# A masked linear layer with a gated LoRA branch: the start-up stage goes through a list scheduler, and token casts and squares change engines

## The chip, the cores and the metric

One Trainium2 chip, all 8 cores. Each core runs the same program on its own 2048 of the 16384 tokens. The metric is the device time of the slowest core in microseconds, the median over several executions.

## The reference, cut to what matters

```python
xn = layernorm(x)                                   # x: 16384 tokens x 4096, no affine part
block_mask = mask.reshape(128, 32, 128, 32).sum(axis=(1, 3)) > 0
s = xn @ (weight * repeat(block_mask, 32, 32)).T    # 4096 x 4096
y = xn @ W_base.T + b_base
z = einsum('bth,erh->bter', xn, lora_A[active])     # 4 experts, rank 8
contribs = einsum('bter,eor->bteo', z, lora_B[active]) * 2.0
logits = (xn @ router_W.T + router_b)[..., active]
alpha = softmax(log(domain_prior[active] + 1e-12) + logits)
g = silu(y + einsum('bteo,bte->bto', contribs, alpha))
out = x + s * g
```

## The kernel before, in words

All operands lie in DRAM in a layout made on the host, features on partitions. A core's tokens are four blocks (t = 0 to 3) of 512 tokens; a block is 16 pieces of 128 x 1024 fp32 (512 KB, two of the 32 contraction chunks). The 4096 output features are 32 weight tiles (i) of 128. For each tile and block there are two groups of 32 accumulating matmuls of 128x128 by 128x512 (`main_group`, L433, the matmul in L437): Y (the base weight `wbp`, with one matmul more for the LoRA branch, L451) and S (the masked weight `wp` times mask). The results are combined by VectorE, ScalarE (Silu) and POOL (`y_evict` L459, `s_evict` L479), and POOL stores them.

**Weights.** A weight tile comes in four quarters of 512 KB. Base quarters are cast to bf16 on ScalarE (`wb_quarter`, L395). The mask is summed over 32 columns on VectorE (`mk_quarter`, L404), then over 32 rows by one matmul (`mk_mm`, L412) and made 0/1 (L416); VectorE multiplies the masked quarter by it (`wm_mult`, L429). Three buffers `wt` hold the bf16 tiles in turn.

**Tokens.** `chunk_pair` (L323) loads a piece, casts it to bf16 on ScalarE into `xn` (L329), squares it (even pieces from bf16 on VectorE into `sqb`, L334; odd ones from fp32 on POOL into a part of `rbc`, L339), and adds both up over the features with matmuls against ones (L344 and L353, four a piece). `stats_finish` (L360) turns the sums into the negative mean and the reciprocal deviation `rbc` and centres the 16 pieces in place (L378). `z_mm` (L549) gives z and the routing logits of a block, 32 matmuls with 36 weight columns; `alpha_a` and `alpha_b` do the softmax, with eight small fp32 matmuls each (L568, L612), and put z times alpha into `zw` (L618). `lora_prep` (L493) selects the active experts' rows with small matmuls (L508, L516, L537).

**Staging.** Every fp32 piece goes through a slot of 512 KB (`load`, L262), handed out in turn: twelve slots at first, of which eight lie in the part of `xn` that block 3 will fill, and four from the point on where block 3 is loaded (L672). All loads are issued by SP, in the order in which `load` is called. A load waits for the last reader of its slot. Dependencies go by resource names: the slots are named `st0`, `st1` and so on, and a selection tile of the routing is also named `st4` (L295 to L299).

**Order.** Each engine runs its instructions in the order in which the builder's functions are called. For the first two weight tiles that order is written out by hand (L627 to L707): block 0's statistics, Y0t0, S0t0, Y1t0 (tile, block), block 1's statistics, the LoRA and routing selection, then pieces of blocks 2 and 3 between groups of tile 0 and 1. From L717 on a loop runs: for each tile the four Y groups (with loads, casts and mask sums of the next tile), then the four S groups (with loads and products of the next tile's masked weight; `mk_mm` of the next tile stands behind the first of them, L743). For tile 1 the Y groups have been done in the start-up stage, so the loop begins with S1t0.

`Builder.op` (L94) works out the waits of an instruction at once, as semaphore counts; `_mkop` (L76) gives the counts.

Of the kernel before, what the change touches and what calls it, by code (L numbers as in the profile page):

```python
# [25 lines left out]
class Ev:  # L26
    __slots__ = ("sem", "count")

    def __init__(self, sem, count=None):
        self.sem = sem  # L30
        self.count = count


# [17 lines left out]
class Builder:
    ENGS = ("sync", "tensor", "vector", "scalar", "gpsimd")
    ENG_SEM = {"tensor": "pe", "vector": "dve", "scalar": "act",
               "gpsimd": "pool"}
# [17 lines left out]

    def ev_at(self, semname, count):
        return Ev(self.sem(semname), count)

    def _mkop(self, eng, fn, wl, inc, tag):  # L76
        if eng == "tensor":
            wl = [w for w in wl if w.sem != "pe"]
        if inc is not None:
# [12 lines left out]
        return ev

    def op(self, eng, fn, reads=(), writes=(), waits=(), inc=None, tag=""):  # L94
        if inc is None and eng in ("vector", "scalar", "gpsimd"):
            inc = (self.ENG_SEM[eng], 1)
        reads = [self.r(x) if isinstance(x, str) else x for x in reads]
        writes = [self.r(x) if isinstance(x, str) else x for x in writes]
        wl = list(waits)
        for rs in reads:  # L100
            if rs.last_w is not None:
                wl.append(rs.last_w)
# [757 lines left out]
```

How the kernel before makes its waits and increments, by code:

```python
        def run(eng):  # L758
            hw = {}
            own = B.ENG_SEM.get(name)
            for o in B.ops[name]:
                for w in o.waits:
                    if hw.get(w.sem, -1) >= w.count:
                        continue
                    eng.wait_ge(semh[w.sem], w.count)
                    hw[w.sem] = w.count
                if o.fn == "NOP_INC":
                    if name == "tensor":
                        ins = eng.matmul(pb[0][0:1, 0:1], nop[0:1, 0:1],
                                         nop[0:1, 0:1], start=True, stop=True)
                    elif name == "gpsimd":
                        ins = eng.memset(nop[0:1, 0:1], 0.0)
                    elif name == "scalar":
                        ins = eng.copy(nop[0:1, 0:1], nop[0:1, 0:1])
                    else:
                        ins = eng.tensor_copy(nop[0:1, 0:1], nop[0:1, 0:1])
                    ins.then_inc(semh[o.inc[0]], o.inc[1])
                    continue
                if o.fn == "WAIT_ONLY":
                    continue
                ins = o.fn(eng)
                if o.inc is not None:
                    ins.then_inc(semh[o.inc[0]], o.inc[1])
```

## Time and profile before

| | us |
|---|---|
| median of three runs | 2032.52 |
| profiled execution, its time | 2033.65 |
| its span, slowest core | 2032.1 (the others 2022.6 and up) |
| TensorE busy | 1927.2 (95%) |
| VectorE, ScalarE, POOL busy | 570.8, 313.8, 550.0 |
| DMA | 308.57 MB, 152 GB/s on average |

"Busy" of TensorE counts instructions with their pipelined ends, so a busy TensorE need not be at its peak rate; the granted clock stands beside it (1.00 is 2.4 GHz, 0.50 is 1.2 GHz). In the rows further down PE is TensorE, DVE VectorE, ACT ScalarE, SPq the queue of SP. A "piece" is 512 KB.

### The profile page before, as it was taken

To read this page: it belongs to the slowest core of one execution; us is meant where nothing else is said; L and a number is where in the kernel's file an instruction comes from. 1 tells how busy PE (TensorE), PEld (TensorE's weight loads), DVE (VectorE), ACT (ScalarE), POOL (GpSimd) and SP (SyncE) were. 2 spreads that over 40 slices of the span, in tenths; PEclk is the share of its full clock that TensorE was granted. 3 is DMA by queue.
4 is the path that set the end of the run, shared out by engine and by line. 5 is a ranking of instruction groups with operands and counts; after the bars stand their busy time and mean duration, and the time that the engine had idled before them with its cause. 6 is when DMAs were issued, how large, how long until landed. Compare 5 with 4: busy or idle time off the path is not lost.

```text
span 2032.1 us, 23975 instructions; the slowest of 8 cores (2022.6 to 2032.1 us)
## 1 busy us (share of the span) xinstructions
PE 1927.2 (95%) x8876; PEld 861.9 (42%) x8876; DVE 570.8 (28%) x703; ACT 313.8 (15%) x366; POOL 550.0 (27%) x420
## 2 busy tenths in 40 slices
PE   4767888999999999999999999999999999999998
PEld 1232333444444444444444444444444444444443
DVE  3424253222222222222222222222222222222220
ACT  4434311111111111100111111101101111111100
POOL 3304312322222222222222222222322222222222
PEclk9979998999999999999999999999999999999999
DMA  8961436444434555444444445544445444555420
GB/s 253 319 200 54 137 131 219 130 136 162 149 125 152 166 166 166 146 141 130 153 150 132 149 161 166 166 162 146 128 137 162 149 128 151 166 166 166 146 83 26
DMA packets 95028, 308.57 MB, mean 152 GB/s; under 512 B 11584, under 2 KB 11840, under 8 KB 94912
## 3 DMA queue, kind: packets, MB, share of 16 engines
q1 hardware_dynamic: 84240, 273.19, 42.8%
q0 software_dynamic: 10240, 33.56, 4.1%
q8 instruction: 71, 1.16, 0.2%
q14 instruction: 45, 0.37, 0.1%
q10 hardware_dynamic: 432, 0.29, 0.1%
HBM read 273.44 MB, written 33.55 MB: 151 GB/s over the span
## 4 chain that ended last, share of the span: by engine, by line
PE 91%; DMA 3%; DVE 2%; issue 1%; POOL 1%; ACT 1%; ACTq 0%; DVEq 0%; SPq 0%; POOLq 0%
PE pb L437 86%; PE pb L553 1%; PE pb L451 1%; POOL rbc L339 1%; DMA xn<-rt 1%; DMA stg<-x 1%; DVE xn L378 1%; PE pb L353 1%; DMA actv_sb<-actv 0%; DMA stg<-mkp 0%; ACT xn L329 0%; PE pb L344 0%; DVE pooled L404 0%; DVE wt L429 0%; ACT gt L532 0%
## 5 line engine op out<-in xcount | busy, mean ns | idle before, releaser
L437 PE MATMUL pb<-xn,wt 128*128 128x512 bf16 x8192 | 1804.5, 380 | 12.6 <-ACT wt L395 5.5
L437 PEld LDWEIGHTS pb<-xn,wt 128*128 128x128 bf16 x8192 | 799.7, 98 | 988.1 <-issue 39.3
L487 POOL TENSOR_TENSOR xr<-gt,xr 128x512 f32<-128x512 f32 x128 | 253.8, 1983 | 515.0 <-DVE gt L484 515.0
L470 POOL TENSOR_TENSOR gt<-gt,rbc 128x512 f32<-128x512 f32 x128 | 161.9, 1266 | 737.0 <-ACT gt L467 737.0
L464 DVE TENSOR_TENSOR gt<-pb,rbc 128x512 f32<-128x512 f32 x128 | 88.5, 692 | 593.9 <-PE pb L451 593.9
L467 ACT ACTIVATE gt<-gt,cf_sb 128x512 f32<-128x512 f32 x128 | 92.3, 722 | 890.7 <-DVE gt L464 890.6
L484 DVE TENSOR_TENSOR gt<-pb,gt 128x512 f32<-128x512 f32 x128 | 88.2, 689 | 493.4 <-PE pb L437 479.3
L395 ACT CAST wt<-stg 128x1024 bf16<-128x1024 f32 x120 | 123.9, 1033 | 620.1 <-PE pb L437 437.6
L404 DVE TENSOR_REDUCE pooled<-stg 128x32 bf16<-128x1024 int32 x124 | 150.4, 1213 | 30.6 <-DMA stg<-mkp 30.1
L429 DVE TENSOR_TENSOR wt<-stg,msk 128x1024 bf16<-128x1024 f32 x128 | 155.8, 1221 | 0.8 <-DMA stg<-wp 0.6
L490 POOL DMA_DIRECT2D out<-xr x128 | 72.3, 565 | 74.6 <-POOL xr L487 70.8
L416 DVE TENSOR_SCALAR msk<-pb 128x128 bf16<-128x128 f32 x32 | 9.3, 292 | 185.4 <-PE pb L412 185.4
L339 POOL TENSOR_TENSOR rbc<-stg 128x1024 bf16<-128x1024 f32 x17 | 32.9, 1932 | 87.4 <-PE pb L353 67.2
L451 PE MATMUL pb<-zw,lB 128*128 128x512 bf16 x128 | 48.6, 381 | 6.2 <-DVE zw L618 6.2
L344 PE MATMUL pb<-xn,cb_sb 128*128 128x512 bf16 x128 | 41.4, 408 | 13.5 <-ACT xn L329 13.5
L339 POOL TENSOR_TENSOR rbc<-xn 128x1024 bf16<-128x1024 f32 x15 | 29.1, 1938 | 63.7 <-DMA xn<-x 50.3
L334 DVE TENSOR_TENSOR sqb<-xn 128x1024 bf16<-128x1024 bf16 x32 | 27.2, 850 | 64.5 <-ACT xn L329 37.1
L378 DVE TENSOR_TENSOR xn<-xn,nm 128x1024 bf16<-128x1024 bf16 x64 | 40.9, 711 | 0.4
L353 PE MATMUL pb<-rbc,cb_sb 128*128 128x512 bf16 x64 | 20.6, 406 | 17.2 <-POOL rbc L339 17.2
L329 ACT CAST xn<-stg 128x1024 bf16<-128x1024 f32 x33 | 33.5, 1041 | 5.9 <-DMA stg<-x 5.2
L329 ACT CAST xn<-xn 128x1024 bf16<-128x1024 f32 x31 | 31.6, 1042 | 10.8 <-DMA xn<-x 10.6
L553 PE MATMUL pb<-xn,lA 128*36 128x512 bf16 x128 | 30.5, 400 | 0.0
(65 smaller groups left out, 181.8 us busy)
## 6 DMA issues: line engine op xcount, KB each, us to landing
stg<-wp SPq DMA_DIRECT2D x128, 512.0 KB, 4.7
stg<-mkp SPq DMA_DIRECT2D x124, 512.0 KB, 6.9
stg<-wbp SPq DMA_DIRECT2D x120, 512.0 KB, 6.1
xr<-x SPq DMA_DIRECT2D x128, 256.0 KB, 6.6
out<-xr POOLq DMA_DIRECT2D x128, 256.0 KB, 4.3
stg<-x SPq DMA_DIRECT2D x33, 512.0 KB, 6.7
xn<-x SPq DMA_DIRECT2D x31, 512.0 KB, 14.4
xn<-wbp SPq DMA_DIRECT2D x8, 512.0 KB, 17.7
```

Source lines behind the costliest of these rows:

```text
L339: lambda e, s=sq, v=v: e.tensor_tensor(s, v, v, ALU.mult),
L395: lambda e, v=v, q=q, ws=ws: e.copy(wt[ws][:, q * 1024:(q + 1) * 1024], v),
L404: return e.tensor_reduce(pooled[:, q * 32:(q + 1) * 32], v.rearrange("p (r c) -> p r c", c=32), mybir.AxisListType.X, ALU.add)
L429: return e.tensor_tensor(o, i1, i2, ALU.mult)
L437: return e.matmul(pb[bank][:], wt[ws][:, kc * 128:(kc + 1) * 128], xkc(t, kc), start=(kc == 0), stop=(kc == NK - 1 and lora is None and no ...
L451: return e.matmul(pb[bank][:], lB[:, i * 128:(i + 1) * 128], zw[:, t * TB:(t + 1) * TB], start=False, stop=True)
L464: lambda e: e.tensor_mul(g, pb[bank][:], rb),
L467: lambda e: e.activation(g, g, AF.Silu, bias=b_sb[:, i:i + 1], scale=1.0),
L470: lambda e: e.tensor_tensor(g, g, rb, ALU.mult),
L484: lambda e: e.tensor_mul(g, pb[bank][:], g),
L487: lambda e: e.tensor_tensor(xr[k][:], g, xr[k][:], ALU.add),
L490: lambda e: e.dma_start(out=d_out[i, t], in_=xr[k][:]),
```

## The change

1. Instructions are first collected with their dependencies. `order()` then simulates the engines with a table of durations (`COST`, `LEN`) and a simple DMA model (0.524 MB in 1.63 us, one after the other, 1.6 us to land) and fixes each engine's queue for everything up to `cut_here()`, that is, the first two weight tiles. At each step it takes the instruction that can start first, at equal times the one planned first. SP keeps the order of requests. Behind the cut (the loop from S1t0 on) the order is that of the calls. Semaphore counts are given afterwards (`finalize`).
2. Loads are requested ahead (`ask`) in one list, and `pump` turns requests into SP loads as slots are given back (`drop`). The list: `cb`; block 0, with `cf` and `actv` behind its fourth piece; base tile 0; router and lora_A; block 1; base tile 1; lora_B; mask and masked weight of tile 0; two residual pieces; block 2; one residual piece; then, with four slots, block 3, mask and masked weight of tile 1, base and mask of tile 2, and the loop's loads as before. The slots are now named `stg0`, `stg1` and so on.
3. A token piece is cast on VectorE and squared on ScalarE from fp32, even and odd pieces alike; `sqb` and `rbc` still take turns. POOL has no squares.
4. The planned order (which decides at equal times): Y0t0, block 1's statistics, Y0t1, Y1t0, S0t0 and the rest as in the diff. Mask and masked weight of tile 0 come after block 1. z of block 0 comes before Y0t1, and the casts of base tile 2 ahead of Y1t3.
5. z takes 128 weight columns (`lA` widened by zeros) in place of 36; of its 128 result rows 36 are used, as before. lora_B uses other buffers than lora_A.

```diff
-    def _mkop(self, eng, fn, wl, inc, tag):
...
+    COST = {"tensor": 0.216, "vector": 0.2, "scalar": 0.3, "gpsimd": 1.3, "sync": 0.06}
+    LEN = {"xc": 1.04, "sqd": 0.72, "xd": 0.62, "sqa": 1.04, "ctr": 0.71, "nm": 0.7, "msq": 0.65,
...
+    def order(self):
...
+        def est(o):
+            t = clock[o.eng]
+            for d in o.deps:
+                lag = 0.0 if d.eng == o.eng else 0.1
+                t = max(t, end[d.n] + lag)
+            return t
...
+            (t, _), o = best
+            if o.eng == "sync":
+                syncq.popleft()
+            else:
+                near = [p for p in ready[o.eng] if p.n < o.n and est(p) < t + 0.15]
+                if near and o.eng != "tensor":
+                    o = min(near, key=lambda p: p.n)
...
+            if o.inc is not None and o.inc[1] == 16:
+                clock[o.eng] = t + self.COST["sync"]
+                dma = max(dma, t + 0.6) + o.cost
+                end[o.n] = dma + 1.6
...
-        B.op(eng, lambda e, v=v, s=src: e.dma_start(out=v, in_=s),
-             writes=[f"st{k}"], inc=(f"sst{k}", 16), tag=tag)
+            B.op("sync", lambda e, v=v, s=src: e.dma_start(out=v, in_=s),
+                 writes=[f"stg{k}"], inc=(f"sst{k}", 16), tag="_".join(map(str, key)))
...
-        B.op("scalar", lambda e, d=dst, v=v: e.copy(d, v),
-             reads=[st], writes=wr, tag=f"xc{t}j{j}")
+        B.op("vector", lambda e, d=dst, v=v: e.tensor_copy(d, v),
+             reads=[st], writes=wr, tag=f"xd{t}j{j}")
...
-            B.op("vector",
-                 lambda e, s=sq, d=dst: e.tensor_mul(s, d, d),
...
-            B.op("gpsimd",
-                 lambda e, s=sq, v=v: e.tensor_tensor(s, v, v, ALU.mult),
...
+        B.op("scalar", lambda e, s=sq, v=v: e.activation(s, v, AF.Square),
+             reads=[st], writes=[sqn], tag=f"sqa{t}j{j}")
+        drop(k)
...
-                return e.matmul(pb[5][0:36, :], lA[:, kc * 36:(kc + 1) * 36],
-                                xkc(t, kc), start=(kc == 0), stop=(kc == NK - 1))
+        return lambda e: e.matmul(pb[5][:], lA[:, kc * 36:kc * 36 + 128],
+                                  xkc(t, kc), start=(kc == 0), stop=(kc == NK - 1))
...
+    stats(0, range(16))
     plan_select()
+    norm(0)
...
     main_group(0, 0, 0, "Y0t0", more=True)
+    stats(1, range(16))
+    norm(1)
+    z_alpha(0)
...
+    z_alpha(1)
+    main_group(1, 0, 1, "Y0t1", more=True)
     main_group(0, 2, 2, "Y1t0", more=True)
...
+    for q in range(4):
+        wm_mult(0, q, 1)
+    main_group(1, 2, 3, "Y1t1", more=True)
+    close(1, 1, 3)
+    main_group(0, 1, 0, "S0t0")
+    s_evict(0, 0, 0)
+    stats(2, range(16))
+    norm(2)
+    main_group(1, 1, 1, "S0t1")
+    s_evict(0, 1, 1)
+    z_alpha(2)
+    main_group(2, 0, 2, "Y0t2", lora=0)
+    y_evict(0, 2, 2)
+    stats(3, range(16))
+    norm(3)
     main_group(2, 1, 3, "S0t2")
...
     main_group(2, 2, 0, "Y1t2", lora=1)
     y_evict(1, 2, 0)
+    z_alpha(3)
+    main_group(3, 0, 1, "Y0t3", lora=0, last=True)
...
     main_group(3, 1, 2, "S0t3", last=True)
     s_evict(0, 3, 2)
+    for q in range(4):
+        wb_cast(2, q, 1)
+        mk_sum(2, q)
     main_group(3, 2, 3, "Y1t3", lora=1, last=True)
     y_evict(1, 3, 3)
+    B.cut_here()
```

## Rows read from the trace of the kernel before

**Rows 1.** The windows: us, then busy us and instructions by engine, granted clock, DMA share, GB/s
```profile
0.00:10.00 10.00, 0.00 (x0) 0.00 (x0) 1.97 (x3) 0.00 (x0) 0.20 (x4) 1.00 0.69 156
...
20.00:120.00 100.00, 59.53 (x290) 22.69 (x288) 47.11 (x64) 52.29 (x58) 30.62 (x16) 0.86 1.00 316
120.00:200.00 80.00, 65.23 (x274) 26.93 (x274) 25.75 (x45) 27.84 (x34) 22.77 (x16) 0.92 0.23 78
200.00:302.00 102.00, 83.81 (x347) 32.84 (x347) 43.22 (x68) 25.81 (x30) 22.83 (x15) 0.93 0.43 141
...
17.00:42.00 25.00, 17.21 (x63) 5.43 (x64) 8.17 (x9) 15.78 (x16) 13.35 (x7) 1.00 1.00 292
97.00:122.00 25.00, 6.52 (x72) 3.08 (x72) 11.70 (x20) 13.41 (x19) 1.89 (x1) 0.55 1.00 322
600.00:2000.00 1400.00, 1400.00 (x6506) 635.39 (x6504) 366.88 (x421) 164.57 (x196) 386.22 (x300) 1.00 0.46 147
```

**Rows 2.** TensorE's timeline, 262 to 360 us: start, us, instructions [idle before, releaser]
```profile
269.77 7.08 PE L553 MATMUL pb<-xn,lA 128*36 128x512 bf16 x32
277.86 1.02 PE L568 MATMUL pb<-cf_sb,zt 4*128 4x4 f32 x8 [1.01 <-DVE zt L559]
...
286.50 1.03 PE L612 MATMUL pb<-cf_sb,aex 128*32 128x128 f32 x8 [0.55 <-DVE msk L416]
...
301.85 7.07 PE L437 MATMUL pb<-xn,wt 128*128 128x512 bf16 x32
316.41 0.27 PE L412 MATMUL pb<-pooled,cb_sb 128*128 128x128 bf16 x1 [7.49 <-DVE pooled L404]
316.47 30.13 PE L437 MATMUL pb<-xn,wt 128*128 128x512 bf16 x128
```

**Rows 3.** The chain that ended last, its end: start us, us, what
```profile
1997.19 27.64 PE pb L437 x128
```

**Rows 4.** The timelines of SP, ScalarE, VectorE and POOL in the first 85 us
```profile
1.06 2.66 SPq L266 DMA_DIRECT2D stg<-x  x4
13.54 5.18 SPq L266 DMA_DIRECT2D xn<-x  x8
84.31 0.33 SPq L266 DMA_DIRECT2D xn<-rt  x1
...
39.57 1.05 ACT L329 CAST xn<-stg 128x1024 bf16<-128x1024 f32 x1 [0.51 <-DMA stg<-x]
...
22.06 1.62 DVE L334 TENSOR_TENSOR sqb<-xn 128x1024 bf16<-128x1024 bf16 x1 [1.73 <-PE pb L353]
42.26 1.90 DVE L378 TENSOR_TENSOR xn<-xn,nm 128x1024 bf16<-128x1024 bf16 x3
...
21.23 1.89 POOL L339 TENSOR_TENSOR rbc<-stg 128x1024 bf16<-128x1024 f32 x1 [8.62 <-PE pb L353]
```

**Rows 5.** The waits of the SP queue to 330 us: us in total, times, longest us
```profile
SPq L765 <- ACT xn L329: 95.3, 27, 39.8
...
SPq L765 <- DVE st L297: 9.7, 1, 9.7
```

**Rows 6.** Groups by line to 330 us, shapes apart: busy us, mean ns, idle before
```profile
L378 DVE TENSOR_TENSOR xn<-xn,nm 128x1024 bf16<-128x1024 bf16 x64 | 40.9, 711 | 0.4
L329 ACT CAST xn<-stg 128x1024 bf16<-128x1024 f32 x33 | 33.5, 1041 | 5.9 <-DMA stg<-x 5.2
L339 POOL TENSOR_TENSOR rbc<-stg 128x1024 bf16<-128x1024 f32 x17 | 32.9, 1932 | 87.4 <-PE pb L353 67.2 <-DMA stg<-x 20.2
...
L429 DVE TENSOR_TENSOR wt<-stg,msk 128x1024 bf16<-128x1024 f32 x10 | 12.4, 1289 | 0.8 <-DMA stg<-wp 0.6
...
L375 DVE TENSOR_SCALAR rbc<-rbc 128x512 f32<-128x512 f32 x4 | 1.7, 427 | 0.4
```

**Rows 7.** The waits of TensorE to 330 us: us in total, times, longest us
```profile
PE pb L451 <- DVE zw L618: 6.2, 3, 4.3
```

**Rows 8.** The DMA issues of the whole run: count, KB each, median us to landing
```profile
stg<-wp SPq DMA_DIRECT2D x128, 512.0 KB, 4.7
```

More of the change, by code:

```diff
@@ L1 @@
+from collections import deque
 import numpy as np
@@ L23 @@
 SCALING = 2.0
[L26 to L31, printed above, removed]
 class Res:
@@ L94, in op, with _mk @@
-    def op(self, eng, fn, reads=(), writes=(), waits=(), inc=None, tag=""):
+    def _mk(self, eng, fn, deps, inc, tag):
+        cost = self.COST[eng]
+        for c in range(len(tag), 0, -1):
+            if tag[:c] in self.LEN and not tag[c:c + 1].isalpha():
+                cost = self.LEN[tag[:c]]
+                break
+        o = Op(eng, fn, deps, inc, tag, len(self.all), cost)
+        self.all.append(o)
+        return o
+    def op(self, eng, fn, reads=(), writes=(), inc=None, tag="",
+           after=()):
@@ L95, in op @@
         if inc is None and eng in ("vector", "scalar", "gpsimd"):
             inc = (self.ENG_SEM[eng], 1)
[L97 to L99 removed]
+        reads = [self.r(x) for x in reads]
+        writes = [self.r(x) for x in writes]
+        deps = list(after)
         for rs in reads:
[L101 to L102 removed]
+            assert rs.last_w is not None, f"{tag} reads {rs.name}, never written"
+            deps.append(rs.last_w)
@@ L152, in validate @@
         for e in self.ENGS:
             for o in self.ops[e]:
-                for w in o.waits:
-                    assert w.count is not None, \
-                        f"unresolved wait in {e}:{o.tag} (sem {w.sem})"
+                for d in o.deps:
+                    if e == "tensor" and d.sem == "pe":
+                        continue
+                    o.waits.append((d.sem, d.count))
+    def validate(self):
         ptr = {e: 0 for e in self.ENGS}
@@ L179, in validate @@
                     o = self.ops[e][ptr[e]]
-                    bad = [(w.sem, w.count, cnt[w.sem]) for w in o.waits
-                           if cnt[w.sem] < w.count]
+                    bad = [(s, c, cnt[s]) for s, c in o.waits if cnt[s] < c]
                     msg.append(f"{e}@{ptr[e]}/{len(self.ops[e])} "
@@ new lines, in build_program @@
+    plan_consts()
+    x_ask(0)
+    queue.insert(4, (("c", "cf"), d_cf, cf[:]))
+    queue.insert(5, (("c", "act"), d_act, actv[:]))
+    for q in range(4):
+        wb_ask(0, q)
+    la_ask()
+    x_ask(1)
+    for q in range(4):
+        wb_ask(1, q)
+    lb_ask()
+    for q in range(4):
+        mk_ask(0, q)
+    for q in range(4):
+        wm_ask(0, q)
+    xr_ask(0, 0)
+    xr_ask(0, 1)
+    x_ask(2)
+    xr_ask(0, 2)
+    queue.append(("four", None, None))
+    x_ask(3)
+    for q in range(4):
+        mk_ask(1, q)
```

633 lines of the change are left out of this document (364 added, 269 removed).

## The prediction

> **What bounds the kernel now.** I read the windows first. From 600 to 2000 us TensorE is busy all the time at full granted clock while the DMA engines are busy 0.46 of it [rows 1]: there only matmuls count, and the change leaves that loop alone (same loads in the same order, same instructions). Before 302 us it differs: the cores load at 316 GB/s from 20 to 120 us, then at 78 and 141 GB/s, and TensorE is busy for 65.2 of 80 and 83.8 of 102 us, at mean clocks of 0.92 and 0.93 [rows 1]. So the first two weight tiles, with the four token blocks coming in, are the only place with anything to win.
>
> Next the end of that stage, in TensorE's timeline: S1t0, the first group of the loop, begins at 301.85 us; a mask matmul behind it waits 7.49 us for VectorE; the 128 matmuls after it take 30.13 us where the last 128 of the kernel take 27.64 [rows 2, 3]. TensorE ends at 1997.19 + 27.64 = 2024.83 us [rows 3]; the profiled execution took 2033.65 us.
>
> Then why the loading stops. The SP queue is in order, and it waits 95.3 us in all for ScalarE's token casts (the longest 39.8) [rows 5]: a load of block 2 or 3 waits for a slot whose cast is itself queued on ScalarE behind evictions that wait for TensorE. And it waits 9.7 us at once for line 297, which writes `st4`, a selection tile with nothing to do with a load: loading slot 4 also carries the name `st4`. So four token loads are issued from 1.06 us and the next only at 13.54 us [rows 4, 5].
>
> **The change, part by part: the loads.** The slots are renamed, so the loads from the fifth on no longer wait for line 297. By 10 us the core had 156 GB/s x 10 us = 1.56 MB [rows 1]; I leave that as it is and count 316 GB/s from there. Block 0 is 8.39 MB and the constants 0.29 MB: (8.68 - 1.56) / 0.316 = 22.5 us, so it is there at 32.5 us; before, ScalarE met the last piece at 39.57 us [rows 4]. In front of block 1's last byte now stand weight tile 0 (2.10 MB), the router and lora_A (2.62 MB) and block 1 (8.39 MB): 13.11 MB, 41.5 us, so 74.0 us. The mask and the masked weight of tile 0 (4.2 MB) have gone behind it. From there on: Wb tile 1, lora_B, mask and W tile 0 and two residual pieces land by 102 us, block 2 by 129.
>
> From a block's last landing to its first centring before took 42.26 - 39.57 = 2.7 us [rows 4], a cast and two statistics matmuls among it. I keep that: block 1 centres from 76.7 us.
>
> **TensorE's work from 76.7 us to S1t0.** By then block 0's statistics, Y0t0, the lora_A selection, z of block 0 and block 1's statistics are done; they are some 46 us of matmuls spread under the loads. Left are eleven weight groups and three z groups of 32 matmuls, 14 x 6.91 us (27.64 / 4 [rows 3]) = 96.7; two blocks of statistics, 128 matmuls at 6.91/32 = 0.216 us, 27.6; eight lora closes and eight lora_B selections, 16 x 0.216 = 3.4; for three blocks the two batches of eight fp32 instructions of the routing, 3 x (1.02 + 1.03) [rows 2] = 6.2. The sum is 133.9 us. z now loads 128 weight columns where it loaded 36; a z group of 36 took 7.08 us by the timeline and S1t0, of 128, took 7.07 [rows 2], so that costs nothing.
>
> Is that work always there? At 76.7 us z1, Y0t1 and Y1t0 start (Wb tile 1 lands at 81), then lora_B, routing and Y1t1: 32 us, until 109, and the masked weight is there at 102 plus a VectorE multiply of 1.29 us [rows 6]. S0t0, S0t1 and block 2's statistics, 27.6 us, lead to 136.6; block 2 is there at 129, centred from 132. z2, Y0t2 and routing lead to 152; S0t2, Y1t2 and block 3's statistics to 180. Block 3 has only four slots, and its statistics come behind z2 and Y0t2 in the order of preference, so it may stand until 150 us with six pieces taken; the other ten need 10 x 1.66 = 17 us plus a landing of 4.7 us [rows 8], to 172, and centring from 175 on. TensorE has work until 180. So each wait has cover, but with a margin of 4 to 8 us only. For margins that don't hold I add 6 us: the longest wait before for the routing's last product is 4.3 us [rows 7], and two shorter ones like it. S1t0 then begins at 76.7 + 133.9 + 6 = 216.6 us.
>
> **VectorE and ScalarE.** ScalarE's cast (1.04 us a piece [rows 6]) becomes its square of the fp32 piece, taken at the same 1.05; 16 x 1.05 = 17 us a block against 26.6 us of loading. POOL's square (1.93 us, [rows 6]) and VectorE's square go. No row has VectorE's cast of 1024 fp32 columns in SBUF. The nearest is the one-input fp32 instruction on 512 columns, 0.43 us; twice that is 0.85, the two-input multiply of 1024 is 1.29 [rows 6]. So 0.43 to 1.29; I take 0.75, between once and twice the nearest row. With centring (0.71 [rows 6]) that is 1.46 us a piece, under the 1.66 us of a load; at the upper end it is 2.0 and would put 16 x 0.34 = 5 us on each of three blocks, 16 us (1955).
>
> VectorE's 1.62 us square at 22.06, beside a POOL square from 21.23 to 23.12, shows that these two hold each other up [rows 4]. The Trainium skill (SBUF — State Buffer, section Who interferes with whom) says that VectorE's copies and casts in a two-port mode and GpSimd lock each other out for whole instructions. By it the new casts would wait for POOL's eviction work, and POOL's stores for them: six evictions under the token blocks, some 2.5 us each, of which about 5 us a block are slack; an estimate of 4 us more on the total, 1943. I don't add it, since POOL has lost its 32 squares.
>
> **After S1t0.** Before, S1t0 to the end took 2033.65 - 301.85 = 1731.8 us. The 7.49 us wait came because ScalarE's casts of Wb tile 2 stood behind the last eviction; they now stand ahead of Y1t3, so the loads behind them move up by two groups, 14 us. I leave 1 us of it. With it goes the loss of clock after the wait, 30.13 - 27.64 = 2.5 us less some 0.2 of counting: 2.3. So 1731.8 - 7.5 - 2.3 + 1 = 1723.0.
>
> Sum: 216.6 + 1723.0 = 1939.6 us against 2033.65 of the profiled execution. The median shown, 2032.52, lies 1.1 below that: **1938.5 us**.
>
> **Rivals.**
> *A, block 3 stands alone.* If it streams at the 141 GB/s that the core had between 200 and 302 us [rows 1], on the same four slots, 8.39 MB take 59.5 us, with only 27.6 us of matmuls beside them: 32 us more, 1972. For it: four slots, and squares whose buffer waits for TensorE. Against: a slot's turn is 4.7 landing + 1.05 square + 0.33 issue = 6.1 us, four of them 344 GB/s [rows 4, 8]. 0.12.
> *B, the order doesn't fit.* The planner fixes each engine's queue from its own constants; TensorE then waits in order where real landings differ. Before lost 80 - 65.2 + 102 - 83.8 = 33 us between 120 and 302 us, and 7 more behind S1t0 [rows 1, 2]. If the new order loses those 40 in place of my 6, it is 1974. For it: matmuls of several groups are interleaved singly, and each late piece stalls all of them. Against: a constant lag is paid once. 0.12, a quarter of it bad enough to lie within 2%.
> *C, slower: the clock.* From 97 to 122 us, with TensorE busy 6.5 of 25 us, the granted clock was 0.55 on average, so mostly the lower level of 1.2 GHz, and the groups after it were slow; at 17.2 busy of 25 us (17 to 42) it stayed at 1.00 [rows 1]. If the interleaved stage stays at the lower level, 133.9 us of matmuls take 267.8: 2073, slower than before; the point is a mean granted clock under 0.59 from 76.7 us on, where 133.9/0.59 - 133.9 = 93 us eat the gain. Against: that stage is busier than 17 to 42 us was. 0.04. The Trainium skill (TensorE: Matmul & The Clock Gate, section HAM oscillation) says that the throttled state is the default and that short bursts with waits between fall back to it each time; the trace agrees at 97 to 122 us, and not at 17 to 42.
> *D, everything fits.* No waits, none of the 1 us, loads at the 322 GB/s of 97 to 122 us (64.0 us less 2% = 1.2), and at that rate from the start, (316 - 156) x 10 us = 1.6 MB or 5 us: 1939.6 - 6 - 1 - 1.2 - 5 = 1926. For it: twelve loads go out at once where four did. 0.04.
> *My forecast*, 1925 to 1955: 0.68.
>
> **Range and chances.** 1925 to 1980 us holds the forecast, D, A and the better part of B. A measurement of this kernel can tell about 2% from no change, 1992 to 2073. Faster: 0.68 + 0.12 + 0.09 + 0.04 = 0.93; within 2%: 0.03 of B and half of C, 0.05; slower: 0.02.
>
> **What would show it.** Right: the second batch of token loads issued right behind the first, the last piece of block 0 met near 33 us, block 1 centred near 77, DMA near 316 GB/s to about 130 us; TensorE busy with granted clock 1.00 from there; S1t0 near 217 with no wait of several us behind it; VectorE casts of 0.6 to 0.9 us. Wrong: TensorE waits of over 10 us in all for token pieces between 130 and 180 us (A), waits spread over many lines (B), a granted clock under 0.9 after 77 us (C), or a loop whose period is no longer that of before.

## The result, and the profile after

The changed kernel takes 1958.88 us (median of four runs, 1958.56 to 1959.98) where the kernel before took 2032.5; the ratio is 0.9639, with a 95% interval of 0.9615 to 0.9662. That is 73.6 us or 3.6% less. The forecast was 1938.5 us with a range of 1925 to 1980: the direction and the order of size were right, the gain was a fifth smaller than forecast (74 of 94 us), and the time lies 4 us above the forecast's own 1925 to 1955. The profiled execution took 1958.56 us, its span is 1957.0. Executions in which one die or both ran at a lower granted clock are left out of all times here (two of the four of the kernel before), and so is the profiled execution of experiment 2 (2046.24 us, with a late stretch at a clock of 0.81) from the table behind the experiments.

The windows of the kernel after, in the columns of [rows 1]:

```profile
0.00:10.00 10.00, 1.98 (x5) 0.42 (x6) 3.46 (x6) 3.31 (x3) 0.20 (x4) 1.00 0.76 184
10.00:20.00 10.00, 7.96 (x24) 3.04 (x22) 4.52 (x12) 5.46 (x7) 0.00 (x0) 0.83 0.96 315
20.00:120.00 100.00, 88.67 (x394) 34.65 (x392) 58.38 (x97) 58.71 (x67) 1.81 (x2) 0.88 0.96 304
120.00:200.00 80.00, 75.83 (x348) 33.17 (x346) 48.04 (x76) 41.95 (x44) 10.02 (x8) 1.00 0.62 189
```

TensorE is busy for 75.8 of 80 us from 120 to 200 us where it was busy for 65.2, at a granted clock of 1.00 where it was 0.92, and in the same stretch the loads come at 189 GB/s and no longer at 78. The one figure under 1.00 behind 20 us is the 0.88 of the row from 20 to 120 us; it matters below.

The stage as a whole, up to the start of S1t0, in the same columns, before and after:

```profile
0.00:301.85 301.85, 211.75 (x918) 84.07 (x919) 120.59 (x188) 110.86 (x125) 78.31 (x51) 0.91 0.58 184
0.00:233.29 233.29, 207.34 (x919) 86.20 (x920) 135.78 (x222) 116.56 (x128) 16.40 (x17) 0.94 0.77 237
```

TensorE does the same work in it (some 919 instructions, 212 and 207 us busy). It stood idle for 90.1 us before and for 26.0 us after: these 64 us are nearly the whole of the 68.6 us by which S1t0 moves.

TensorE's timeline around the end of the start-up stage, which answers to [rows 2]:

```profile
233.29 7.07 PE L571 MATMUL pb<-xn,wt 128*128 128x512 bf16 x32
243.72 0.22 PE L545 MATMUL pb<-pooled,cb_sb 128*128 128x128 bf16 x1 [3.37 <-DVE pooled L536]
243.78 27.79 PE L571 MATMUL pb<-xn,wt 128*128 128x512 bf16 x128
```

S1t0 begins at 233.29 us in place of 301.85 (forecast 216.6), the mask matmul behind it waits 3.37 us in place of 7.49 (forecast 1), and the 128 matmuls after that take 27.79 us in place of 30.13, so the loss of clock is gone as forecast. From S1t0 to the end the forecast is met within 2.3 us: 1958.56 - 233.29 = 1725.3 against 1723.0. What was missed lies ahead of 233 us, 16.7 of 19 us.

**One line to measure by.** The mask matmul of tile 2 is the last thing that the start-up stage can hold up. From its start to the end of the run the kernels of this study take 1714.8 to 1717.6 us, whatever was done before it (the table stands behind the experiments). A kernel's time can so be read off one row of TensorE's timeline, to within 3 us.

VectorE's timeline, the end of blocks 0, 1 and 3 (casts L445, statistics L482, centring L490, z of block 0 L724):

```profile
33.35 0.69 DVE L445 CAST xn<-stg 128x1024 bf16<-128x1024 f32 x1 [0.58 <-DMA stg<-x]
...
36.10 1.29 DVE L490 TENSOR_TENSOR xn<-xn,nm 128x1024 bf16<-128x1024 bf16 x2
...
75.75 0.69 DVE L445 CAST xn<-xn 128x1024 bf16<-128x1024 f32 x1 [1.17 <-DMA xn<-x]
82.50 0.68 DVE L724 TENSOR_TENSOR zt<-pb,rbc 4x512 f32<-4x512 f32 x1 [6.06 <-PE pb L703]
83.83 0.69 DVE L482 TENSOR_SCALAR nm<-pb 128x512 bf16<-128x512 f32 x1 [0.64 <-DVE zt L724]
84.63 1.29 DVE L490 TENSOR_TENSOR xn<-xn,nm 128x1024 bf16<-128x1024 bf16 x2
...
194.82 0.69 DVE L490 TENSOR_TENSOR xn<-xn,nm 128x1024 bf16<-128x1024 bf16 x1
```

Block 0's last piece is met at 33.35 us (forecast 32.5), and its centring begins 2.75 us behind it, as forecast. Block 1's last piece is cast at 75.75 (forecast 74.0), but its centring begins only at 84.63 (forecast 76.7). The idle time ahead of the row at 82.50 names the reason: VectorE had nothing to do for 6.06 us and waited for TensorE. Block 3 is centred from 194.82 (forecast 175).

SP's timeline (start, time over which the issues spread, what):

```profile
1.49 1.84 SPq L370 DMA_DIRECT2D stg<-x  x4
...
4.77 5.71 SPq L370 DMA_DIRECT2D xn<-x  x8
...
146.28 39.11 SPq L370 DMA_DIRECT2D stg<-x  x16
```

The first twelve loads now follow one another, and the pieces of block 3 begin at 146.28, when the slots of block 2 come free. The next view is that of the windows again, 5 us each, for the stretch in which block 1 comes in:

```profile
50.00:55.00 5.00, 2.75 (x27) 1.33 (x27) 1.39 (x2) 3.83 (x6) 0.00 (x0) 0.92 1.01 347
55.00:60.00 5.00, 5.00 (x26) 1.83 (x24) 2.60 (x4) 2.77 (x3) 0.00 (x0) 0.50 0.99 319
60.00:65.00 5.00, 5.00 (x19) 1.63 (x19) 2.26 (x4) 1.93 (x4) 0.00 (x0) 0.50 1.00 329
65.00:70.00 5.00, 5.00 (x18) 2.04 (x17) 2.08 (x3) 2.88 (x3) 0.00 (x0) 0.72 1.01 331
70.00:75.00 5.00, 5.00 (x25) 2.25 (x23) 2.08 (x3) 3.51 (x4) 0.00 (x0) 1.00 1.03 309
```

A busy column of 5.00 of 5 with 18 or 19 instructions in it, and of 25 a few lines further down: the clock column explains the difference. From 55 us to about 68 TensorE runs at 1.2 GHz, just while it does block 1's statistics. At full clock the work of 55 to 70 us would have taken (5 + 5) x 0.50 + 5 x (1 - 0.72) = 6.4 us less. The stretch ahead of it, 50 to 55 us, is the thin one: busy for 2.75 us, with the narrow selection matmuls in it. The Trainium skill (TensorE: Matmul & The Clock Gate, section HAM oscillation) says that short bursts of matmuls between waits for DMA fall back to the throttled clock each time. These rows agree in part: a stretch with waits stands ahead of the fall, but TensorE's longest idle time in it is 1.57 us (ahead of 52.91 us).

The cores of this one execution show what the low clock costs. Block 1's last piece is cast at 75.75 us on core 0 (the one shown so far) and at 75.95 on core 3, but on core 3 the clock is back sooner. The windows from 55 to 68 us, core 0 and then core 3:

```profile
55.00:68.00 13.00, 13.00 (x52) 4.59 (x51) 6.25 (x9) 6.53 (x8) 0.00 (x0) 0.51 1.00 327
55.00:68.00 13.00, 13.00 (x68) 5.57 (x67) 5.49 (x8) 8.66 (x11) 0.00 (x0) 0.89 1.00 333
```

On core 3 block 1 is centred from 80.69 us, 3.9 us earlier. The eight cores fall into two groups: 79.8 to 81.5 us where the mean clock of these 13 us is 0.65 or more (cores 2, 3, 4 and 6), 83.7 to 84.6 where it is 0.57 or less. On cores 0 and 3 TensorE is busy for the same 2.75 us of the 5 ahead, so the thin stretch alone doesn't tell how long the clock stays low.

TensorE's groups from 84.6 to 233.3 us, shapes apart:

```profile
L571 PE MATMUL pb<-xn,wt 128*128 128x512 bf16 x353 | 107.2, 380 | 0.0
...
L777 PE MATMUL pb<-cf_sb,aex 128*32 128x128 f32 x32 | 6.4, 283 | 1.2 <-DVE aex L769 1.2
L733 PE MATMUL pb<-cf_sb,zt 4*128 4x4 f32 x26 | 4.9, 257 | 0.0
```

`alpha_a` and `alpha_b` have four fp32 matmuls each, not eight as the kernel's description says: the rows count two instructions for each. The mean of an instruction (380 ns) is not its price, since they overlap; the price is the distance from one start to the next, as in this stretch of TensorE's timeline:

```profile
99.87 0.41 PE L777 MATMUL pb<-cf_sb,aex 128*32 128x128 f32 x2
100.21 0.39 PE L571 MATMUL pb<-xn,wt 128*128 128x512 bf16 x1
100.53 0.41 PE L777 MATMUL pb<-cf_sb,aex 128*32 128x128 f32 x2
```

One fp32 matmul (two instructions) and one matmul of a weight group take 100.53 - 99.87 = 0.66 us together. Less 0.216 that is 0.44 us for the fp32 one (0.41 for one of L733, from 110.68 to 111.31 us); in a batch of four it is 1.03 / 4 = 0.26 [rows 2].

### The profile page after: what moved, and what is told of

It is laid out like the page before. It is cut to its first block, busy times and chain, and to the rows that moved or that the text cites. A ratio compares the mean times of both kernels' runs of the same rounds, so it can differ in the third digit from the quotient of the medians.

```text
span 1957.0 us, 24041 instructions; the slowest of 8 cores (1952.3 to 1957.0 us)
## 1 busy us (share of the span) xinstructions
PE 1920.5 (98%) x8876; PEld 863.4 (44%) x8876; DVE 582.6 (30%) x736; ACT 318.6 (16%) x368; POOL 490.2 (25%) x388
## 4 chain that ended last, share of the span: by engine, by line
PE 94%; DMA 4%; DVE 1%; ACT 1%; issue 1%; POOL 0%; SPq 0%; DVEq 0%; ACTq 0%; POOLq 0%
PE pb L571 88%; DMA stg<-x 3%; PE pb L703 1%; PE pb L585 1%; PE pb L472 1%; PE pb L463 1%; DMA stg<-mkp 1%; PE pb L777 0%; DVE pooled L536 0%; ACT sqb L451 0%; DVE wt L562 0%; ACT L754 0%; PE pb L733 0%; DVE lB L695 0%; ACT rbc L451 0%
## 5 line engine op out<-in xcount | busy, mean ns | idle before, releaser
L571 PE MATMUL pb<-xn,wt 128*128 128x512 bf16 x8192 | 1824.8, 379 | 3.1 <-ACT wt L523 2.6
L562 DVE TENSOR_TENSOR wt<-stg,msk 128x1024 bf16<-128x1024 f32 x124 | 150.6, 1216 | 3.1 <-DMA stg<-wp 3.0
L463 PE MATMUL pb<-xn,cb_sb 128*128 128x512 bf16 x128 | 51.3, 421 | 16.8 <-DVE xn L445 14.9
L703 PE MATMUL pb<-xn,lA 128*128 128x512 bf16 x128 | 49.1, 385 | 0.4 <-DVE xn L490 0.4
L490 DVE TENSOR_TENSOR xn<-xn,nm 128x1024 bf16<-128x1024 bf16 x64 | 39.2, 686 | 0.4
L445 DVE CAST xn<-stg 128x1024 bf16<-128x1024 f32 x36 | 26.5, 745 | 37.0 <-DMA stg<-x 36.8
L472 PE MATMUL pb<-sqb,cb_sb 128*128 128x512 bf16 x64 | 26.0, 430 | 2.2 <-ACT sqb L451 2.1
L463 PEld LDWEIGHTS pb<-xn,cb_sb 128*128 128x128 bf16 x128 | 12.5, 102 | 34.8 <-issue 27.0
L445 DVE CAST xn<-xn 128x1024 bf16<-128x1024 f32 x28 | 21.1, 768 | 14.5 <-DMA xn<-x 14.5
L472 PE MATMUL pb<-rbc,cb_sb 128*128 128x512 bf16 x64 | 25.2, 412 | 0.2 <-ACT rbc L451 0.2
L451 ACT ACTIVATE rbc<-stg 128x1024 bf16<-128x1024 f32 x18 | 19.0, 1057 | 10.8 <-DMA stg<-x 5.8
```

Source lines behind the costliest of these rows:

```text
L463: lambda e, t=t, kc=kc: e.matmul(pb[6][:], ones, xkc(t, kc), start=(kc == 0), stop=(kc == NK - 1)),
L472: lambda e, kc=kc, h=h, sq=sq: e.matmul(pb[7][:], ones, sq[:, h * TB:(h + 1) * TB], start=(kc == 0), stop=(kc == NK - 1)),
L562: return e.tensor_tensor(o, i1, i2, ALU.mult)
L571: return e.matmul(pb[bank][:], wt[ws][:, kc * 128:(kc + 1) * 128], xkc(t, kc), start=(kc == 0), stop=(kc == NK - 1 and lora is None and no ...
```

## The experiments

**1. The slot names alone, in the kernel before.** Nothing else of the change is in it.

```diff
-             writes=[f"st{k}"], inc=(f"sst{k}", 16), tag=tag)
-        return f"st{k}", v
+             writes=[f"stg{k}"], inc=(f"sst{k}", 16), tag=tag)
+        return f"stg{k}", v
```

> The kernel before with its slots renamed (stg0, stg1 ...) and nothing else: the loads of slots 4 to 11 no longer wait for line 297. If the early start of the loads carries to the end of the start-up stage, block 0 is met about 6 us earlier (33 in place of 39.6) and the time falls by 5 to 8 us, to about 2026. If the later waits of the SP queue for ScalarE's casts set the end (95 us of them), nothing of it arrives: 2031 to 2034.

Measured: 2032.57 us, ratio 0.9987 (0.9958 to 1.0016), no change: the rival's outcome, in the time. The rows of ScalarE, VectorE, POOL and TensorE, in this order:

```profile
33.88 1.04 ACT L329 CAST xn<-stg 128x1024 bf16<-128x1024 f32 x1 [0.21 <-DMA stg<-x]
...
40.23 1.90 DVE L378 TENSOR_TENSOR xn<-xn,nm 128x1024 bf16<-128x1024 bf16 x3
...
35.40 1.89 POOL L339 TENSOR_TENSOR rbc<-stg 128x1024 bf16<-128x1024 f32 x1 [0.89 <-PE pb L353]
38.18 1.89 POOL L339 TENSOR_TENSOR rbc<-stg 128x1024 bf16<-128x1024 f32 x1 [0.89 <-PE pb L353]
...
315.99 0.27 PE L412 MATMUL pb<-pooled,cb_sb 128*128 128x128 bf16 x1 [10.35 <-DVE pooled L404]
```

The last piece is met 5.7 us earlier than in [rows 4], but POOL's squares, one each 2.78 us, now set the end of block 0's statistics; of the 5.7 us 2.0 are left at the centring. At S1t0 3.3 us are left, and the wait of the mask matmul has grown from 7.49 to 10.35 us: it begins at 315.99 in place of 316.41. Each link downstream took a part, and the last took the rest.

**2. The change without its list scheduler.** The queues of all engines in the order of the calls, everything else as in the kernel after.

```diff
-        self.ops = self.order()
+        self.ops = {e: [o for o in self.all if o.eng == e] for e in self.ENGS}
```

> The changed kernel with every engine's queue in the order of the calls, without the list scheduler; loads, names and engines as changed. If the scheduler is what fills TensorE while block 1 and block 3 stream in, TensorE waits some 12 us in each of them and 2.7 us at each normalization, 35 us in all: about 1990. If the order of the loads and the free slots carry the gain, it stays within 10 us of the changed kernel: 1960 to 1969.

Measured: 2029.32 us, ratio 0.9981 (0.9946 to 1.0017). Both expectations missed: without the scheduler nothing of the gain is left. The request list, the twelve slots, the exchange of engines and the new planned order carry none of it by themselves, in this order of calls; another order written by hand wasn't tried. The loads stall as before: 93 GB/s from 120 to 200 us and 142 from 200 to 302.

**3. Which queue carries it.** The scheduler as it is, but once TensorE, once VectorE, ScalarE and POOL may only take the head of their queue in order of calls.

```diff
-        syncq = deque(o for o in head if o.eng == "sync")
+        FIXED = ('sync', 'tensor')
+        fixq = {e: deque(o for o in head if o.eng == e) for e in FIXED}
...
-                if e == "sync":
-                    cand = [syncq[0]] if syncq and left[syncq[0].n] == 0 else []
+                if e in FIXED:
+                    f = fixq[e]
+                    cand = [f[0]] if f and left[f[0].n] == 0 else []
```

The second kernel has `('sync', 'vector', 'scalar', 'gpsimd')` there.

> Theory (what the list scheduler gains, it gains on TensorE: matmuls of a group whose operands are late are overtaken by another chain's): with TensorE held to call order and the other queues still chosen by the scheduler, nearly all of the 70 us that the scheduler is worth (2029.3 without it, 1958.9 with it) are lost: 2005 to 2030, S1t0 from 280 us on. Rival (the gain is on the other engines: casts, squares and evictions no longer stand behind one another in call order): TensorE's order matters little, 1960 to 1980, S1t0 at 235 to 255.

> Theory (TensorE carries the gain): with VectorE, ScalarE and POOL held to call order and TensorE alone free, at most 20 us are lost: 1960 to 1980, S1t0 at 235 to 255. Rival (the other engines carry it): 2005 to 2030, with S1t0 from 280 us on. If both orders are needed together, this run and its companion both lie above 2000.

Measured: 2021.33 us (0.9948, 0.9933 to 0.9964) with TensorE held and 2018.24 us (0.9933, 0.9912 to 0.9955) with the others held. The first run came as its theory has it, but the second shows that TensorE's order doesn't carry the gain alone: the third outcome that the second expectation names holds, both lie above 2000. Against experiment 2 either half alone is worth 8 to 11 us, both together 70. The pieces of block 3 show why. SP's timeline with TensorE held:

```profile
181.20 55.87 SPq L372 DMA_DIRECT2D stg<-x  x16
```

and with the others held:

```profile
174.38 54.27 SPq L372 DMA_DIRECT2D stg<-x  x16
```

They begin at 181.20 and 174.38 us, against 146.28. A slot comes free when VectorE has cast and ScalarE has squared its piece; the square needs its buffer back from TensorE's statistics; and the casts stand on VectorE among evictions that need TensorE's groups. The longest wait of the SP queue to 330 us, with TensorE held and then with the others held, agrees:

```profile
SPq L969 <- ACT sqb L453: 89.4, 22, 47.1
SPq L969 <- DVE xn L447: 54.5, 26, 26.5
```

With TensorE held it is ScalarE's squares: ScalarE itself waits 58.6 us at evictions for VectorE and 16.9 us for a square's buffer from TensorE. With the others held it is VectorE's casts, and VectorE waits 27.5 us at evictions for TensorE's groups. In the kernel after SP's two waits are 31.1 and 21.5 us. TensorE's longest waits when it is held:

```profile
PE pb L735 <- DVE zt L726: 23.0, 4, 7.6
PE pb L465 <- DVE xn L447: 20.4, 16, 8.1
PE pb L779 <- DVE aex L771: 12.2, 4, 3.7
```

The first and the third are the routing's two batches (35.2 us in eight waits): in call order TensorE stands still while VectorE and ScalarE do the softmax, and in the kernel after another chain's matmuls fill that time (1.6 us). With the others held, the loss stands elsewhere, at the mask matmul:

```profile
300.31 0.27 PE L547 MATMUL pb<-pooled,cb_sb 128*128 128x128 bf16 x1 [17.34 <-DVE pooled L538]
```

**4. The exchange of engines undone in the kernel after.** Casts on ScalarE, squares on VectorE and POOL as before, with the scheduler told their durations.

```diff
-        B.op("vector", lambda e, d=dst, v=v: e.tensor_copy(d, v),
+        B.op("scalar", lambda e, d=dst, v=v: e.copy(d, v),
...
-        B.op("scalar", lambda e, s=sq, v=v: e.activation(s, v, AF.Square),
+            B.op("vector", lambda e, s=sq, d=dst: e.tensor_mul(s, d, d),
...
+            B.op("gpsimd", lambda e, s=sq, v=v: e.tensor_tensor(s, v, v, ALU.mult),
```

> The changed kernel with the token casts back on ScalarE and the squares back on VectorE (even pieces, from bf16) and POOL (odd pieces); scheduler and loads as changed. If the loads pace the blocks at 1.66 us a piece, the swap is worth little, since 1.04 us of ScalarE a piece and 1.93 us of POOL in two pieces fit under it: 1957 to 1966. If the longer chain from a landing to its statistics and the collision of VectorE and POOL set the pace, it loses 15 us or more: 1975 and up.

Measured: 1973.86 us, ratio 0.9686 (0.9617 to 0.9756), so 15 us slower than the kernel after: nearer to the rival. TensorE's waits:

```profile
PE pb L467 <- ACT xn L445: 17.1, 10, 9.9
PE pb L549 <- DVE pooled L540: 7.0, 1, 7.0
PE pb L476 <- POOL rbc L455: 5.5, 11, 0.7
```

Two of the three lines are the engines that the change took the work from. Block 1 is centred at 88.93 us and S1t0 begins at 243.34, 10 us later than in the kernel after, and the mask matmul waits 3.6 us longer. Not all of it is waits for these engines: of the 10 us 4.3 are there at the centring and 3.4 are a second stretch of low clock behind it (0.54 from 85 to 90 us, 0.78 from 90 to 95). Casts and squares were exchanged together, so what each is worth is open.

**5. The planner's gap between two matmuls.** `order()` adds 0.15 us to a matmul's end for everyone who needs its result, TensorE's next one of the same chain too. To the planner a chain is so never ready at once, another chain is, and it changes chains at each step, whatever the planned order says. The edit takes the 0.15 out between two matmuls:

```diff
                 lag = 0.0 if d.eng == o.eng else 0.1
+                if d.eng == o.eng == "tensor":
+                    lag = -0.15
```

> The changed kernel whose planner does not count 0.15 us of tail between two matmuls of TensorE, so that a chain of matmuls is continued and not swapped with another one at every step; only TensorE's order differs (and what the planner derives from it). If the matmul-by-matmul mixing costs time (small fp32 and selection matmuls between large ones, z between the statistics of block 1, a lag that the fixed order can't catch up), S1t0 begins 8 to 14 us earlier, block 1 is centred near 78 us, and the time is 1945 to 1951. If the missing 20 us lie in the clock and in the loads alone, it stays at 1956 to 1962.

Measured: 1952.34 us, ratio 0.9584 (0.9528 to 0.9641), 6.5 us faster than the kernel after. Its windows where the clock had fallen:

```profile
50.00:55.00 5.00, 4.46 (x47) 2.41 (x48) 1.39 (x3) 3.83 (x6) 0.00 (x0) 1.00 1.02 328
55.00:60.00 5.00, 5.00 (x25) 2.24 (x23) 2.11 (x4) 3.17 (x3) 0.00 (x0) 1.00 1.00 329
```

VectorE's timeline at block 1's first centring:

```profile
79.05 1.29 DVE L492 TENSOR_TENSOR xn<-xn,nm 128x1024 bf16<-128x1024 bf16 x2
```

TensorE's timeline, a batch of the routing and the end of the stage:

```profile
101.45 1.05 PE L735 MATMUL pb<-cf_sb,zt 4*128 4x4 f32 x8
...
234.91 0.27 PE L547 MATMUL pb<-pooled,cb_sb 128*128 128x128 bf16 x1 [6.68 <-DVE pooled L538]
```

The clock of the profiled core stays at 1.00 from 45 us to the end of the stage (two of the eight cores still fall for some 3 us near 53), block 1 is centred 5.6 us earlier, the fp32 matmuls stand in batches (four of them 1.05 us), and S1t0 begins at 221.16 us, 12.1 us earlier. Of these 3.3 are given back at the mask matmul, which waits 6.68 us in place of 3.37, since the mask of tile 2 comes through the staging slots in turn with the base pieces, and its landing, not TensorE, sets that row. Another 2.5 go behind that longer wait, where the granted clock falls (0.57 from 235 to 240 us).

**6. The mask of tile 2 ahead of its base pieces.** Once in the kernel after, once on top of experiment 5.

```diff
     for q in range(4):
-        wb_ask(2, q)
         mk_ask(2, q)
+    for q in range(4):
+        wb_ask(2, q)
...
     for q in range(4):
-        wb_cast(2, q, 1)
         mk_sum(2, q)
+    for q in range(4):
+        wb_cast(2, q, 1)
```

> The changed kernel with the four mask pieces of tile 2 loaded and summed ahead of that tile's four base pieces, in place of turn about. If the 3.4 us that TensorE waits behind S1t0 are only the place of the last mask piece in the four-slot queue, the wait goes and with it 3 to 4 us: 1955 to 1956. If the base casts or the loads behind them are late in its place, it stays at 1958 to 1960.

> The kernel e4_notail with the same edit. There TensorE waits 6.7 us behind S1t0 for the same mask sum, so the mixing of matmuls had cost 12 us of which half came back as this wait. If that is so, 6 to 8 us go: 1944 to 1947. If the queue of loads as a whole is the limit at this place, 1950 to 1953.

Measured: in the kernel after 1955.25 us in the profiled execution (ratio 0.9623, 0.9595 to 0.9651), 3.3 us faster than the profiled execution there; on top of experiment 5 1943.71 us, ratio 0.9563 (0.9535 to 0.9591). Both as expected, the second 0.3 us under its range. The mask matmul no longer waits in either; on top of experiment 5 it begins at 228.21 us. This is the fastest kernel of the study, 15 us under the kernel after and 89 us under the one before.

**7. The mask of tile 1 ahead of block 3 too**, on top of the last one: `mk_ask(1, q)` in front of the pieces of block 3, `mk_sum` and `mk_mm` of tile 1 in front of its statistics.

> The kernel e6_notail_mask2 with the four mask pieces of tile 1 loaded ahead of block 3, in the twelve slots, and summed ahead of block 3's statistics. If the loads between block 2 and block 3 have room (block 3 waits for slots and squares, not for the DMA engines), it costs nothing and frees the tail: within 2 us of e6. If block 3 is paced by its loads, 2.1 MB in front of it put 6.6 us more of waits on TensorE: 5 us or more slower than e6.

Measured: 1944.22 us, ratio 0.9565 (0.9546 to 0.9584): the same. The 2.1 MB ahead of block 3 cost nothing, and there was no wait left for them to free.

**8. The bytes in front of block 1.** The mask and the masked weight of tile 0 (4.19 MB) are requested ahead of block 1 again, in the kernel after: `mk_ask(0, q)` and `wm_ask(0, q)` in front of `x_ask(1)`, and `mk_sum`, `mk_mm`, `wm_mult` of tile 0 in front of block 1's statistics.

> The changed kernel with mask and masked weight of tile 0 (4.2 MB, 13.3 us at 316 GB/s) loaded and taken ahead of block 1 again, as in the kernel before; scheduler, names and engines as changed. If the bytes in front of block 1 set when TensorE's full work begins, as the prediction has it, it loses 8 to 13 us: 1967 to 1972. If the scheduler fills TensorE whatever the order of the loads, 1956 to 1962.

Measured: 1968.16 us, ratio 0.9680 (0.9658 to 0.9702), 9 us slower, as expected. VectorE's timeline:

```profile
90.55 0.69 DVE L445 CAST xn<-stg 128x1024 bf16<-128x1024 f32 x1 [0.98 <-DMA stg<-x]
...
92.89 1.29 DVE L490 TENSOR_TENSOR xn<-xn,nm 128x1024 bf16<-128x1024 bf16 x2
```

The last piece comes 14.8 us later than at 75.75 (4.19 MB at 316 GB/s are 13.3), so the bytes in front of it set its landing. The centring comes only 8.3 us later, because in the kernel after TensorE and not the load was last; here it follows the cast after 2.3 us. The size is as expected, the path not quite: S1t0 begins only 5.0 us later, at 238.29, and the rest is a longer wait of the mask matmul (6.32 us in place of 3.37) and the lower clock behind it.

**9. What the planner's gap costs, in two parts.** Both kernels are copies of the first kernel of experiment 6 (S1t0 at 233.46, no mask wait), with the edit of experiment 5 for a few matmuls only: first for the 32 fp32 ones of the routing, then for the 64 narrow selection matmuls of lora_A and the router.

```diff
+                if d.eng == o.eng == "tensor" and o.tag.startswith(("ltr", "atr")):
+                    lag = -0.15
```

The second has `("sela", "selr")` there.

> Beside the run with the mask of tile 2 ahead of its base pieces (1955.25 us, S1t0 at 233.46, no mask wait), of which this is a copy in which only the 32 fp32 routing matmuls stand together in batches of four again. Theory (each fp32 matmul that stands between 512-column ones costs 0.44 us where it costs 0.26 in a batch, 32 x 0.18 = 5.8): block 1 is centred at 84 to 85 as there, S1t0 at 227 to 229, 1949 to 1951 us. Rival (the price is that of the alternation of the large groups, not of the fp32 matmuls): S1t0 at 232 to 234, 1954 to 1957 us.

> The same copy, in which only the 64 narrow selection matmuls of lora_A and the router stand together in batches of eight. Theory (spread between the statistics and Y0t0 they leave the stretch from 50 to 55 us thin, the granted clock falls to 0.50 behind it and block 1's statistics end 6 us late): no 5 us stretch from 55 to 70 us under a granted clock of 0.9, block 1 centred at 78 to 80, S1t0 at 227 to 229, 1949 to 1951 us. Rival (z of block 0 standing between block 1's statistics delays them, whatever the clock): block 1 centred at 83 to 85, S1t0 at 232 to 234, 1954 to 1957 us.

Measured: 1950.82 us with the fp32 matmuls together (ratio 0.9521, 0.9464 to 0.9577). Block 1 is centred at 84.48 as expected, S1t0 begins at 230.10: 3.4 us earlier where 4.5 to 6.5 were expected, with a stretch of low clock behind the centring (0.66 from 85 to 90 us) that the other kernel's profiled core hasn't. By the medians of the eight cores block 1 is centred at the same time in both (83.5 us) and the mask matmul begins 4.1 us earlier. So their price is there, a little smaller than worked out from the starts. With the selection matmuls together 1947.92 us (0.9506, 0.9437 to 0.9575), S1t0 at 227.04, 6.4 us earlier. The clock of the second kernel:

```profile
50.00:55.00 5.00, 3.23 (x24) 1.30 (x23) 1.39 (x2) 3.64 (x5) 0.00 (x0) 0.58 1.00 328
55.00:60.00 5.00, 5.00 (x19) 2.04 (x18) 2.08 (x3) 2.11 (x2) 0.00 (x0) 0.73 1.02 328
60.00:65.00 5.00, 5.00 (x25) 2.29 (x24) 2.08 (x3) 3.19 (x4) 0.00 (x0) 1.00 1.01 327
```

Here the expectation was half right. The clock still falls, at 50 us already, but is back before 60 us and not only at 68; a second, shorter fall follows (0.81 and 0.84 from 75 to 85 us). Block 1 is centred at 81.65 us on the profiled core, 4.2 us earlier than in the kernel that it is a copy of (85.84), and not at 78 to 80; the median of the eight cores is 78.9 us against 83.5. The rival is out: z of block 0 still alternates with block 1's statistics in this kernel, and the time is won all the same. Together the two parts move S1t0 by 3.4 + 6.4 = 9.8 us, and the two kernels of experiment 6 stand 12.2 us apart there. By the medians of the eight cores, at the mask matmul, it is 4.1 + 6.2 = 10.3 of 10.5 us. So these two groups of small matmuls are most of the price of the gap; for the alternation of the large groups 0 to 2 us are left.

**The measuring row.** Start of S1t0, start of the mask matmul and time of each profiled execution, us:

| kernel | S1t0 | mask matmul | time | time - mask matmul |
|---|---|---|---|---|
| before | 301.85 | 316.41 | 2033.65 | 1717.2 |
| 1, slot names | 298.57 | 315.99 | 2033.50 | 1717.5 |
| 3, TensorE held | 296.26 | 307.28 | 2023.94 | 1716.7 |
| 3, the others held | 275.15 | 300.31 | 2017.68 | 1717.4 |
| 4, engines as before | 243.34 | 257.37 | 1974.93 | 1717.6 |
| 8, tile 0 first | 238.29 | 251.68 | 1968.12 | 1716.4 |
| after | 233.29 | 243.72 | 1958.56 | 1714.8 |
| 6, mask of tile 2 first | 233.46 | 240.37 | 1955.25 | 1714.9 |
| 5, no gap | 221.16 | 234.91 | 1952.20 | 1717.3 |
| 6 on top of 5 | 221.30 | 228.21 | 1943.39 | 1715.2 |
| 7, mask of tile 1 early | 222.60 | 229.51 | 1944.35 | 1714.8 |
| 9, fp32 together | 230.10 | 237.01 | 1951.89 | 1714.9 |
| 9, selection together | 227.04 | 233.95 | 1948.98 | 1715.0 |

The last column has two levels: some 1717 where the mask matmul waited 3.9 us or more, and 1715 where it waited 3.4 or not at all. That is the loss of clock behind a long wait, which the forecast put at 2.3 us: the 128 matmuls behind the mask matmul take 29.4 to 30.1 us before and in experiments 4, 5 and 8, and 27.79 in the kernel after and where nothing waits.

## Why the prediction was right and where it failed

**Right: what bounds it, and after S1t0.** The start-up stage alone was open, and TensorE's list of 512-column matmuls there was complete: from 84.6 us to S1t0 the trace has 352 matmuls of weight groups (the 353rd of the row above is S1t0's first), 96 of z, 128 of statistics and 16 of closes and selections, 592 of 0.216 us, 127.9 us, against 592 in the sum. After block 1's centring the clock is 1.00; 1725.3 us follow S1t0 against 1723.0. TensorE's waits in that stretch are 6.0 us where 6 were put in, but that is luck: the 6 were waits for the routing's last product, and of the measured 6.0 the routing has 1.2 and token pieces 4.1 (3.1 for casts, 1.0 for squares). Rival C didn't come, nor A: block 3 came 20 us later than forecast, and TensorE lost no more than these 4.1 us by it. That 1958.88 still lies in the range of 1925 to 1980 is owed to the room left for A and B and not to the sum, which missed by 19 us. Of rival D a part came: 184 GB/s in place of 156 in the first ten microseconds, and 315 in the next ten, without block 0 being there any sooner than forecast (33.35 us against 32.5).

**Failed: "block 1 centres from 76.7 us" (8 us of the 19).** The step took the last landing plus 2.7 us, that is, it took TensorE to be up to date with the statistics at 75 us. The landing was late by 1.75 us only (304 GB/s and not 316). The other 6.2 us are TensorE's, which had statistics queued up to 83 us: 13 us at 1.2 GHz cost 6.4 us of matmul time, and the comparison of cores 0 and 3 shows 3.9 us of it at the centring. The 32 matmuls of z of block 0 (6.9 us) stand between these statistics as well; experiment 5 and the second kernel of experiment 9 have them there too and are centred earlier. The sentence "some 46 us of matmuls spread under the loads" hid it: nobody asked at what clock these 46 us run when they are spread. Rival C had put the fall behind 77 us, where it would have cost most, and not ahead of it, where the rows of before already showed one at 97 to 122 us [rows 1]. Experiments 5 and 9 show a remedy; what exactly brings the clock down in these stretches, and for how long, stays open.

**Failed: the routing's 6.2 us in the sum of 133.9 (5.8 of the other 8.8 us).** It took three blocks' batches, 24 fp32 matmuls, at their durations from before. Four of block 0 also fall behind the centring, and a batch no longer is one: 28 fp32 matmuls stand in the stretch, by the starts 16 at 0.44 us and 12 at 0.41, so 12.0 us where 6.2 was taken. The whole stretch from the centring to S1t0 is 148.7 us; less 6.0 of waits, 127.9 of matmuls of 512 columns, these 12.0 and 0.1 for two mask matmuls, 2.7 us are left that no list of waits shows and that stay unexplained. Rival B had "matmuls of several groups are interleaved singly" and looked for the loss in waits; the loss was in the price of a matmul between others. Taken by itself (experiment 9) it is worth 3.4 us at S1t0 and 4.1 by the medians of the eight cores, where these 28 prices less 0.26 each come to 4.7.

**Mis-sized: the mask wait, "I leave 1 us of it" (2.4 us).** The casts stand ahead of Y1t3 as said, but mask and base pieces come in turn through the same slots, and with TensorE earlier the landing is what is late. Experiments 1, 5 and 6 show this row in three sizes (10.35, 6.68, none).

**Unproven parts: the loads and the engines.** The forecast described the gain as that of loads and full queues and put no price on the scheduler alone. Experiment 2 shows that without it all else gives nothing, experiment 3 that neither TensorE's queue nor the others carry it alone. The order of the loads has its price in experiment 8 (9 us, of which 5 at S1t0). The exchange of engines was costed at little, since each engine stays under the rate of the loads; by experiment 4 it is worth 15 us. Casting and squaring apart, the wider z and the other buffers of lora_B were not undone one by one. The cast itself was well taken: 0.75 us forecast, and measured 0.69 us undisturbed with a mean of 0.745 to 0.768 over the groups of 36 and 28.

## What to carry to other kernels

Find the last instruction that the stage can hold up, here one matmul, and measure each edit by its start: a gain that doesn't move that row is given back on the way. Where several engines hand buffers round, an order on one of them is worth little until the others follow; try them together before dropping either. A planner that sorts by first-possible start needs exact ends: 0.15 us too much on a chained matmul mixed small matmuls among large ones, and that cost some 12 us of price and clock that no wait in the trace shows (6.5 as long as the mask of tile 2 was late as well).

## What the runs showed that was not expected

The price of an fp32 matmul depends on its neighbours: 0.26 us in a batch, 0.44 us by the starts between 512-column ones. In the rows it shows in no wait and hardly in its mean time.

TensorE can be busy for 5.00 of 5 us at 1.2 GHz for 13 us in a row (55 to 68 us), behind a stretch in which it was busy for 2.75 us of 5. On other cores of the same execution the low clock lasts some 3 to 10 us only, and the slowest core sets the time.

VectorE's casts beside POOL are held up. The timelines of VectorE and of POOL in the kernel after:

```profile
120.36 1.76 DVE L445 CAST xn<-xn 128x1024 bf16<-128x1024 f32 x1
...
119.81 1.76 POOL L607 TENSOR_TENSOR gt<-gt,rbc 128x512 f32<-128x512 f32 x1 [3.74 <-ACT gt L604]
```

The cast begins while POOL's instruction runs and ends 0.55 us behind it, at 1.76 us in place of 0.69. Four of the 64 casts do so (1.57 to 1.77 us), the other sixty take 0.67 to 0.70; a cast that begins ahead of POOL's instruction isn't held up (123.27 us, 0.69, with POOL's from 123.71). Over the 64 casts that is (745 - 690) x 36 + (768 - 690) x 28 ns = 4.2 us. The Trainium skill (SBUF — State Buffer, section Who interferes with whom) has the rule that VectorE in a two-port mode and GpSimd lock each other out for whole instructions; the trace agrees. The forecast's 4 us by that rule were meant as time on the total, and these 4.2 us are VectorE's own, so that the two are alike is luck. No run shows what they cost the total; VectorE waits 51 us for token loads in that stage, which leaves room for them.
